# Gated cross-attention block: one tile of the key layer ahead of a score pass, and three operations of VectorE in another order

## What was changed

In step 1 TensorE's first tile of the key layer of chunk 2 (12 matmuls) goes from behind the scores of chunk 1 to ahead of them. On VectorE, in the same step, the low part of x1(2) goes ahead of that of the second half of Wo, and the two low parts of attention(0) go ahead of VectorE's part of the spread of chunk 1. No operation is added or taken away.

```diff
             def tensor_step(i):
                 if final(i - 1):
                     return last_tensor_step(i)
+                if first(i - 1):
+                    k_layer(2, "q", (0,))
                 score(i)
                 if final(i):
                     o_layer(i - 1, "v", i, (0,))
@@
                 if first(i - 1):
-                    k_layer(2, "q", (0,))
                     turn_x1(2)
                     k_layer(2, "q", (1,))
                     q_layer(2, "v", 1)
@@
             def second_step():
                 scores_turn(1)
                 softmax_a(1)
+                x1_low(2)
                 w_low(WO, 1)
-                x1_low(2)
                 softmax_b(1)
                 k_turn(2, 0)
                 k_turn(2, 1)
-                spread_first(1)
                 attn_low(0, 0)
                 attn_low(0, 1)
+                spread_first(1)
                 q_turn(2, 0)
                 q_turn(2, 1)
                 q_bias(2)
```

## What the kernel has to compute

```python
def attention(q, k, v):                      # B, S, D = 4, 512, 512; H, HD = 16, 32
    Q = (q @ Wq.T + bq).reshape(bs, sl, H, HD)
    K = (k @ Wk.T + bk).reshape(bs, sl, H, HD)
    V = (v @ Wv.T + bv).reshape(bs, sl, H, HD)
    score = einsum('bshd,bsgd->bshg', Q, K)
    weight = softmax(score, axis=-1)
    attn = einsum('bshg,bsgd->bshd', weight, V).reshape(bs, sl, nf)
    return attn @ Wo.T + bo

x = x + tanh(g_xattn[0]) * attention(layernorm(x), ctx_2048, ctx_2048)
x = x + tanh(g_ffn[0]) * (layernorm(x) @ (weight * scale_weight[:, None]).T + bias)
```

## Baseline

| | us |
|---|---|
| median of 3 runs | 275.53 |
| lowest and highest run | 274.62, 276.86 |
| span of the profiled execution | 272.0 |
| TensorE matmuls busy (PE) | 261.9 (96%) |
| VectorE busy (DVE) | 218.3 (80%) |
| ScalarE busy (ACT) | 154.0 (57%) |
| GpSimd busy (POOL) | 102.6 (38%) |
| share of PE in the chain that ended last | 78% |
| share of DVE in it | 11% |

### One profiled run, no edit

How to read it: one execution, slowest core, us unless ns; L and a number is a source line. 1 busy time by engine, 2 the same in 40 slices (tenths; PEclk the granted TensorE clock), 3 DMA queues, 4 the chain that set the end, 5 groups by cost and what they waited for, 6 DMA issues and landing times.

```text
span 272.0 us, 7917 instructions
## 1 busy us (share of the span) xinstructions
PE 261.9 (96%) x3124; PEld 213.7 (79%) x3124; DVE 218.3 (80%) x360; ACT 154.0 (57%) x351; POOL 102.6 (38%) x113
## 2 busy tenths in 40 slices
PE   6999998999999899999999999999999999989995
PEld 6778886888888688887888788887888878767775
DVE  2697998899829983899929996599948997798983
ACT  4566968844882559334890548625493357448310
POOL 3028721321680257321652237402573214413731
DMA  6999880440496048342474245550453420241313
GB/s 202 387 304 354 163 219 4 120 116 8 166 309 143 1 157 264 124 77 76 161 233 113 34 153 174 174 116 0 154 189 120 82 77 2 80 80 37 119 40 116
DMA packets 57830, 37.03 MB, mean 136 GB/s; under 512 B 35920, under 2 KB 45392, under 8 KB 57808
## 3 DMA queue, kind: packets, MB, share of 16 engines
q1 hardware_dynamic: 57808, 36.73, 45.6%
HBM read 25.71 MB, written 11.01 MB: 135 GB/s over the span
## 4 chain that ended last, share of the span: by engine, by line
PE 78%; DVE 11%; ACT 3%; issue 3%; DMA 2%; SPq 1%; DVEq 0%; ACTq 0%
PE acc L480 64%; PE attn_ps L640 4%; PE score_ps L614 4%; PE score_ps L518 2%; DMA late<-wv_t 2%; PE acc L508 2%; ACT late L823 2%; DVE turned L1079 1%; DVE stats L978 1%; DVE wv_parts L959 1%; DVE late L1148 1%; DVE k_t L1039 1%; DVE spread L1126 1%; SPq L396 1%; PE acc L518 1%
## 5 line engine op out<-in xcount | busy, mean ns | idle before, releaser
L480 PE MATMUL acc<-wf_parts,x_parts 128*128 128x512 f32 (+1 forms) x204 | 45.9, 379 | 0.2 <-DVE late L1155 0.2
L1328 POOL TENSOR_TENSOR rstd<-var_eps,minus_half 128x2 f32<-128x2 f32 (+1 forms) x19 | 15.1, 797 | 78.9 <-DVE var_eps L989 78.9
L480 PEld LDWEIGHTS acc<-wf_parts,x_parts 128*128 128x128 f32 x204 | 36.5, 188 | 7.6 <-ACT x_parts L721 0.6
L823 ACT ACTIVATE late<-attn_ps 32x256 f32<-32x256 f32 x108 | 40.5, 375 | 3.1 <-PE attn_ps L640 0.7
L480 PE MATMUL acc<-wo_parts,xa_parts 128*128 128x512 f32 x168 | 40.4, 392 | 0.2 <-DVE xa_parts L959 0.2
L480 PEld LDWEIGHTS acc<-wo_parts,xa_parts 128*128 128x128 f32 x168 | 31.2, 188 | 7.6 <-DVE xa_parts L959 1.1
L480 PE MATMUL acc<-wv_parts,ctx_parts 128*128 128x512 f32 x144 | 34.9, 396 | 0.0
L480 PE MATMUL acc<-wk_parts,ctx_parts 128*128 128x512 f32 x144 | 34.7, 395 | 0.0
L795 ACT ACTIVATE k_keys<-k_t,bk_keys 128x64 f32<-128x64 f32 x112 | 27.6, 341 | 12.3 <-DVE k_t L1039 12.0
L480 PEld LDWEIGHTS acc<-wk_parts,ctx_parts 128*128 128x128 f32 x144 | 26.5, 188 | 5.9
L480 PEld LDWEIGHTS acc<-wv_parts,ctx_parts 128*128 128x128 f32 x144 | 26.4, 188 | 5.4
(11 more groups left out here) (120 smaller groups left out, 447.2 us busy)
## 6 DMA issues: line engine op xcount, KB each, us to landing
x_norm<-x SPq DMA_DIRECT2D x8, 512.0 KB, 5.5
v_scratch<-v_or_norm SPq DMA_DIRECT2D x8, 512.0 KB, 3.5
v_keys<-v_scratch SPq DMA_DIRECT2D x16, 256.0 KB, 4.0
x_res<-x SPq DMA_DIRECT2D x8, 512.0 KB, 3.8
ctx_raw<-ctx_t SPq DMA_DIRECT2D x7, 512.0 KB, 4.8
out<-late SPq DMA_DIRECT2D x13, 256.0 KB, 2.0
x_scratch<-raw_spare SPq DMA_DIRECT2D x5, 512.0 KB, 3.0
raw_spare<-x_scratch SPq DMA_DIRECT2D x20, 128.0 KB, 2.8
```

The costliest lines, as they stand in the source:

```text
L480: last = pe.matmul(dst, left(a, k), right(b, k), start=(n == 0), stop=(n == len(terms) - 1))
L823: nc.scalar.activation(attn_rows(g, q), attn_block(g, q), ACT.Identity).then_inc(a_out, 1)
L1328: nc.gpsimd.tensor_tensor(rstd[which][:, t], var_eps[which][:, t], minus_half[:, t], ALU.pow).then_inc(n_rstd[which], count)
```

## Forecast, written ahead of the run

TensorE was taken as dense where the change acts, but for one 1.29 us hole, with VectorE's dense chain setting its next step. The sum was 275.53 - 1.3 (hole) + 2.1 (wait) = 276.3 us, range 274.2 to 278.3.

## Timing with the edit

Run time went up by 0.58%.

The changed kernel took 276.97 us (median of 20 runs) beside 274.94 us for the kernel before (median of 20 runs): a ratio of 1.0058 with a 95% interval of 1.0032 to 1.0084, or 0.9 to 2.3 us more (1.6 by the ratio itself). Two of the changed kernel's 20 runs, at a granted clock of 0.988, count as slow and are left out of the ratio, but not of the medians. Its profiled execution took 275.28 us, with a span of 273.6 us (272.0 before).

The account below looks back on a forecast made before the run.

Parts of the forecast that it names:

- The hole in the score pass closes: TensorE, score pass of chunk 1: twelve 512-column matmuls let instruction supply catch up, removing about 1.3 us, work unchanged.
- The prediction's way to a slower kernel: Score pass keeps its hole: scores 2.95 us late instead of 1.25, TensorE leaves transposes about 2.5 late, time 278.1 us.
- The scores come 1.25 us later: TensorE's score pass of chunk 1 ends at 49.4 us instead of 48.15, delaying VectorE's transpose of the scores.
- VectorE hands the whole delay on, as the reordering only permutes its work: VectorE, dense from 48.16 to 63.58 us: residual of chunk 0, statistics and second normalization come about 1.25 us later.
- each moved operation finds its input ready: VectorE's dense stretch after the scores: every operation moved ahead has its input ready, so the reorderings only permute work.
- 0.4 us of slack at the transposes, so 0.8 us remains: TensorE, second normalization's transposes: slack covers about 0.4 of 1.25 us; TensorE waits some 2.2 and leaves 0.8 late.
- It is kept to the end: After the value layer: the 0.8 us passes to context conversion, ScalarE's attention copies and VectorE's next dense stretch, never recovered.

Follow-up runs that it names:

- second comparison: No edit: the changed kernel run once more beside the kernel before on one chip; ratio 1.0024 (0.9987 to 1.0060), medians 275.50 and 275.06 us.

## Looking back

### Why the prediction was right, and where it was short

The prediction was 276.3 us and a loss of 0.8 us. Measured were 276.97 us and, by the ratio, 1.6 us (0.9 to 2.3) over the kernel before. In a second comparison the changed kernel was 0.7 us over, with an interval from 0.4 under to 1.7 over. In the traces, from the start of the attention pass of chunk 0 ("attention(0)") to the scores of chunk 2, the changed kernel lost 0.96 us, and 0.90 in a second trace of it. That the forecast time comes so near is in part luck: it was added up from a median of 3 runs, 275.53 us, which lay 0.6 us over the 274.94 of 20 runs.

**Main cause.** The changed kernel is slower because its first key tile, 3.0 us of TensorE, stands ahead of the scores of chunk 1, and VectorE's dense chain of work starts with those scores. The score pass starts 2.88 us later (4.45 us after the start of attention(0) instead of 1.57) and is 1.58 us shorter without its hole (1.59 instead of 3.17 us), so VectorE starts 1.3 us later. TensorE pays at the transposes of the second normalization, where it waits 0.17 and 1.77 us and before waited for nothing. What shows it: with TensorE's order kept as changed, but 1.2 us of work (the low part of half of Wo) moved from VectorE's dense stretch into its idle time ahead of the scores, TensorE passed from attention(0) to the next chunk's scores in 35.33 us instead of 36.53, under the 35.57 of the kernel before, and the kernel's time was 0.998 of before (0.9947 to 1.0014). The same move in the kernel before won nothing (1.0005; 35.53 us).

**The hole in the score pass closes.** Right. It was predicted as a late supply of instructions that 12 long matmuls would give time to catch up; that they close it is shown, that it is the supply is inferred from the hole's place and from packets on the instruction queue. With them between the two passes there was no hole. With them ahead of both it was back, 1.46 us long, after 28 weight loads of the pass instead of 40, that is at the same instruction of the program. The kernel then took 277.79 us, 1.0103 of before. The prediction's way to a slower kernel had the scores late by the whole tile and 2.5 us lost; that is what this order did, and its trace shows 2.44 us lost from the value layer ahead of it to the scores of chunk 2.

**The scores come 1.25 us later.** Right, 1.32.

**VectorE hands the whole delay on, as the reordering only permutes its work.** Roughly right, with one thing not seen: 1.08 of the 1.32 us arrived at the residual of chunk 0. From the scores to the softmax's second half VectorE took 55.05 - 50.04 = 5.01 us instead of 53.41 - 48.16 = 5.25. Before, VectorE's low part of x1(2) (the normalized rows of chunk 2) was held back a little by its high part, which ScalarE wrote only from 51.57 to 52.65 us. That input also makes the order matter. With VectorE's reordering alone, behind the early scores, VectorE idled 1.27 us for that input and the kernel took 1.0060 of before; "each moved operation finds its input ready" holds only behind the later scores. With TensorE's move alone the loss was 0.91 us in the trace, with both 0.96: the costs of the two parts do not add, because the later scores hide that input's lateness.

**0.4 us of slack at the transposes, so 0.8 us remains.** This is the term that was mis-sized: the slack was about 0.15 us, and 0.96 us of loss remained. In the kernel before the normalization of the second tile was done at 70.02 and the value layer's second tile, which follows the transposes, started at 70.64, 0.62 us later. In the changed kernel, where TensorE waited for that normalization, it was done at 71.66 and the value layer's second tile started at 72.13, 0.47 us later. The difference, 0.15 us, is all that the kernel before had to give. The prediction took the transposes' start from the chain, which dates it at 70.01, where the row ahead ends; in the timeline they start at 69.84, and so it found more slack than there was. With 0.15 the sum closes: 1.08 - 0.15 = 0.93 us, the delay of the value layer's second tile in the table, and 0.96 at the scores of chunk 2. Two errors partly cancelled: the delay that reached this place was overestimated (1.25 against 1.08), and so was the slack. The wait itself was forecast as some 2.2 us and shows as 1.94 us of idle time.

**It is kept to the end.** Right: from the scores of chunk 2 to TensorE's last row 185.15 us before and 185.23 after.

Of the 1.6 us in the first comparison 0.96 to 1.04 is thus accounted for, and lies inside its interval. The trace's other 0.56 us lies ahead of the first changed instruction, where starts of attention(0) from 43.41 to 46.09 were seen in kernels that do the same up to there. The granted clock may hold another part of the timed loss: the ten of the changed kernel's 20 runs at a mean granted clock of 0.998 or more have a median of 275.87 us, 0.9 over the kernel before's 274.94. Below 0.998 were 13 of the changed kernel's 32 runs on record, and 7 of 55 of the kernel before. Whether the change brings these runs about stays open, as most were not taken side by side and none of them at 0.994 left a trace.

### What to carry to other kernels

Before moving work ahead of a pass on the busiest engine, ask which other engine starts a dense chain on that pass's result, and whether that chain ends in something the busiest engine waits for. Here such a chain turned 1.3 us of closed idle time into a loss. When a hand-off comes later, the engine that waits for it has idle time ahead of it (here 3.03 us): work of its dense stretch that is ready that early belongs there, and that is worth its length only if no other input holds the stretch back. Test the parts of a joint change alone as well: here they cost 0.91 and 1.07 us, and 0.96 together, so their costs could not have been added. To find how long a step can be late for nothing, subtract starts from starts of one view.

### What the runs showed of the hardware

**Instruction supply.** In the kernel before TensorE's score pass of chunk 1 stops for 1.29 us after 40 of its 128 pairs of a weight load and a short matmul, and waits for nothing that the profile shows. One packet on the instruction queue falls into this place, at 44.4 + 18 x 0.01 = 44.58 us, and TensorE goes on at 46.95, 2.37 us later. The DMA view of 44.4 to 44.8 us in 40 slices (busy share in tenths, then the queue with its packets, MB and share):

```profile
DMA  0000000000000000009000000000000000000000
...
q8 instruction: 1, 0.02, 15.0%
```

With VectorE's reordering alone the packet is at 46.1 us and the hole ends at 48.46; with the tile ahead of attention(0) it is at 48.2 and the hole ends at 50.52: 2.3 to 2.4 us each time. In the changed kernel the packet is at 45.01 us, and 2.4 us later (47.4) TensorE is still in the key tile; it reaches the same instruction, 28 pairs into the score pass, at about 48.42 + 28/128 x 1.59 = 48.8 us, so nothing stops. That the packet is TensorE's own, and that the hole waits for it, is inferred from these times; the trace labels neither. The Trainium skill ("Runtime: NRT & Kernel Launch", section "Instruction fetch mechanics") says that instructions are refilled in 16 KiB blocks of 256 instructions and that this is mostly hidden. The packet's 0.02 MB agrees, as far as its rounding goes. That it is hidden holds here where 12 long matmuls stand between the two passes of short ones. Where the passes were adjacent, with a matmul and its weight load every 11 ns (1.43 us for 128, start to start), TensorE stopped for 1.25 to 1.46 us, in each of the four kernels that have them so.

**VectorE beside GpSimd.** VectorE's part of the spread took 1.78 us where it overlapped GpSimd's part, and 1.48 us where it did not; the low part of attention(0), which then took its place, rose from 1.28 to 1.58 us. GpSimd's and VectorE's rows before, then after:

```profile
56.02 1.47 POOL L1367 TENSOR_TENSOR spread<-probs_t,same_token 128x768 f32<-128x768 f32 x1 [5.99 <-DVE probs_t L1109]
```

```profile
57.06 1.78 DVE L1126 TENSOR_TENSOR spread<-probs_t,same_token 128x1280 f32<-128x1280 f32 x1
```

```profile
57.66 1.47 POOL L1368 TENSOR_TENSOR spread<-probs_t,same_token 128x768 f32<-128x768 f32 x1 [7.75 <-DVE probs_t L1110]
58.70 1.58 DVE L960 TENSOR_TENSOR x_parts<-late,x_parts 128x512 fp32r<-128x512 f32 x2
60.21 1.48 DVE L1127 TENSOR_TENSOR spread<-probs_t,same_token 128x1280 f32<-128x1280 f32 x1
```

The "spread" lays the softmax's result out for the attention pass; GpSimd makes one part of it and VectorE the other. The cost of 0.30 us went with whichever VectorE operation stood beside GpSimd's, and the reordering did not change the sum. The Trainium skill ("SBUF — State Buffer", section "SBUF: two separate sides") says that a VectorE operation with two SBUF inputs and a GpSimd operation that reads SBUF take a shared port pair in turn, the later one waiting until the first is done. These rows agree in direction but not in size: the overlap with GpSimd's row was 0.43 us each time (57.06 to 57.49, and 58.70 to 59.13), and VectorE lost 0.30. The end of a GpSimd row is rough in the profile, so how much of the 0.43 us the wait took stays open.
